# A Macaron block on one core: the seam between the first expert phase and attention

## The chip, the cores and the metric

The kernel runs on one core of one Trainium2 chip. The metric is the device time of one execution in microseconds. Before the change it is 861.62 us, the median of three runs (861.29 to 861.75).

## The reference

The input `x` has 2 x 1024 tokens of 128 numbers. Three steps follow each other, each on the layer-normalised `x`:

```python
x = x + 0.5 * ffn(layernorm(x))     # 8 experts, top 2 of 8 by a softmax router
x = x + attention(layernorm(x))     # 16 heads of 64, causal, keys and values from a latent of 128
x = x + 0.5 * ffn(layernorm(x))     # the same experts again

# ffn: for each expert e
h = layernorm(relu(xt @ W1[e] + b1[e])) * g1[e] + be1[e]      # 128 -> 512
y = layernorm(relu(h @ W2[e] + b2[e])) * g2[e] + be2[e]       # 512 -> 128
out = sum over the two chosen experts of gate * y

# attention
latent = x @ w_kv_down
k, v = split(latent @ w_kv_up)
q = x @ w_q
y = softmax(causal(q k^T / 8)) v
out = y @ w_out
```

## The kernel before, in words

`program` (L1833) keeps `X` in SBUF as 16 tiles of 128 tokens and calls three phases: `ffn_phase` with tag `f0`, `attention_phase`, `ffn_phase` with tag `f1`. Each phase opens a Block of its own, in which every engine has its own instruction stream, and the first two are each followed by a barrier of all engines, the clearing of their semaphores and another barrier (`cleanup_on_exit`). The order on each engine is written out by hand, and semaphores tie the engines together.

An expert phase routes the tokens, sorts them into 39 tiles of 128 rows, each with one expert, and runs them through a loop of 39 steps. POOL gathers the rows of each tile from DRAM with an indirect DMA (L403) and scatters the results to `y_rows` in DRAM (L408). In phase `f0` SyncE also stores the prepared weights, one piece for each step from the fourth on (`keep_piece`, L348), so that `f1` can load them. `W1` (16 KB on each partition) is read for the last time when `W1h` and `W1l` are made, before the loop.

After the loop comes the drain. SyncE waits for all scatters and reads the two results of each token back as `Yk`, in four DMAs: first half and second half of the tokens, each for k = 0 and k = 1 (L367 to L371). ScalarE loads its table for Exp and computes the gate's exponential, VectorE makes `gate` (L914 to L918). Then VectorE adds the first half to `X` by itself (L923); of the second half ScalarE multiplies k = 0 by its gate (L563), POOL multiplies k = 1 (L426), and VectorE adds both products (L932, L934). Then follows the barrier.

Attention's head (L1145 to L1825) starts by loading five weights, `wd`, `wv`, `wq`, `wk`, `wo`. VectorE measures `X` (L1768, L1771), normalises it together with ScalarE into `xn`, and then takes the largest magnitude of each weight (L1784 to L1788). ScalarE rounds the weights (`wd_h`, `wv_h`, `wqk_h`) and POOL makes their low halves (L1290 to L1294). POOL joins the maxima over the partitions with `partition_all_reduce` (L1296), from which VectorE derives all scales (L1795 to L1807). TensorE turns `xn` into `xnT` (L1614), kept as a high part (ScalarE) and a low part (VectorE, `low_of`, L1647), and computes the latent from it as three products for each quarter (`split_product`, L1432), again kept as `latT_h` and `latT_l`. Then come the first four projections (`project`, L1438), the values V, and the loop over 16 pairs of heads. VectorE runs the four `latT_l` after the scales and, through its order, the projections wait for both. POOL's later work for the head is scaling `wo` (L1299 to L1303), and its memsets of V, `fill`, `zero_rows` and `mx` stand at the beginning of its stream (L1282 to L1288).

## Time and profile before

| what | us |
|---|---|
| median of three runs | 861.62 |
| the profiled execution, its own time | 862.51 |
| its span, first to last instruction | 860.8 |
| first expert phase, until `X` is complete | 0 to 183.14 |
| from complete `X` to the first instruction of attention | 183.14 to 188.5 |
| attention's head, until the first projection starts | 188.5 to 217.57 |
| attention's projections, values and loop, until `X` is complete again | 217.57 to 693.0 |
| second expert phase | 694.3 to 860.8 |

The profile shows one execution, with the time on each engine. A timeline lists the instructions with their start and duration in us and, in square brackets, the idle time of the engine before them and what ended it. "issue" there means that the profile shows nothing that the engine waited for. Consecutive equal instructions are merged into one row with their count. SPq is the queue of SyncE, which issues DMAs.

### The profile page before, as it was taken

The numbers are of one execution on the slowest core, as the hardware profiler recorded it, in microseconds if no ns is written. First come the engines' busy times: TensorE is split into PE (matmuls) and PEld (weight loads), VectorE is DVE, ScalarE is ACT, GpSimd is POOL, SyncE is SP. The second block draws the span as 40 slices with busy tenths as digits, with TensorE's granted clock in tenths as the row PEclk, the third lists the DMA queues.
The fourth block names the chain that finished last, engine by engine and source line by source line (L and its number), as shares of the span: only waits on it lengthen the run. The fifth ranks groups of instructions, "written<-read, shape, count | busy, mean of one in ns | idle before, by whom it ended". The sixth has DMA issues, their size and how long they took to land. (4 is left out here: it accounts for less than half of the span.)

```text
span 860.8 us, 25008 instructions
## 1 busy us (share of the span) xinstructions
PE 696.7 (81%) x7181; PEld 487.2 (57%) x7181; DVE 639.6 (74%) x1947; ACT 648.3 (75%) x1251; POOL 570.1 (66%) x625
## 2 busy tenths in 40 slices
PE   4959999302889999999999999999998651999960
PEld 4437777202645666666666666666665450777740
DVE  5867788555887888778888788887887177587773
ACT  6367777424669999999999999999999640777761
POOL 3164777423208988988889888898889702477751
PEclk8769999756899999999999999999999855999995
DMA  7331334143303343343433434334342172111115
GB/s 252 97 80 36 105 112 126 49 124 92 85 1 75 87 99 75 85 99 84 101 70 85 105 84 98 69 84 110 80 91 50 31 239 97 36 51 54 50 37 154
DMA packets 91169, 76.17 MB, mean 88 GB/s; under 512 B 43491, under 2 KB 71331, under 8 KB 90726
## 3 DMA queue, kind: packets, MB, share of 16 engines
q1 hardware_dynamic: 86118, 65.21, 29.7%
q0 software_dynamic: 4992, 10.23, 4.8%
q8 instruction: 29, 0.48, 0.2%
q14 instruction: 30, 0.25, 0.1%
HBM read 24.65 MB, written 12.46 MB: 43 GB/s over the span
## 5 line engine op out<-in xcount | busy, mean ns | idle before, releaser
L1242 POOL TENSOR_TENSOR at_Pl<-at_Pf,at_Ph 128x512 f16<-128x512 f32 x288 | 331.9, 1159 | 49.4 <-ACT at_Ph L1323 46.0
L1316 ACT ACTIVATE at_Pf<-at_bank,lnscale,at_unscale 128x512 f32<-128x512 f32 x288 | 223.2, 775 | 16.4 <-PE at_bank L1479 4.4
L1323 ACT ACTIVATE at_Ph<-at_Pf 128x512 f16<-128x512 f32 x288 | 179.4, 623 | 0.0
L1667 DVE CUSTOM_DVE_ANT_0 at_mx_masked<-at_bank,maskrow 128x128 bf16<-128x128 f32 (+3 forms) x256 | 124.9, 489 | 44.4 <-PE at_bank L1457 40.4
L403 POOL DMA_INDIRECT f_xg<-x_rows,f_gat_u x78 | 83.0, 1064 | 94.3 <-DVE f_gat_u L828 71.0
L1494 PE MATMUL at_bank<-at_V,at_Ph 128*128 (+1 forms) x1152 | 140.7, 194 | 3.2 <-POOL at_Pl L1242 3.2
L1496 PE MATMUL at_bank<-at_V,at_Ph 128*128 (+1 forms) x1152 | 137.6, 194 | 0.0
L1498 PE MATMUL at_bank<-at_V,at_Pl 128*128 (+1 forms) x1152 | 136.9, 195 | 0.0
L1471 PE MATMUL at_bank<-at_QQ,at_KK 128*128 128x512 f16 (+3 forms) x384 | 126.4, 329 | 8.2 <-ACT at_Pf L1316 7.6
L1494 PEld LDWEIGHTS at_bank<-at_V,at_Ph 128*128 128x128 f16 x1152 | 109.0, 98 | 25.6 <-issue 6.5
L1475 PE MATMUL at_bank<-at_QM,at_KM 128*128 128x512 f16 (+3 forms) x384 | 122.1, 327 | 1.1 <-DVE at_QM L1701 1.1
L1457 PE MATMUL at_bank<-at_KK,at_QQ 128*128 128x512 f16 (+3 forms) x384 | 121.6, 331 | 0.8 <-DVE at_mx L1667 0.6
L408 POOL DMA_INDIRECT y_rows<-f_yo,f_sca_u x78 | 76.7, 983 | 59.4 <-DVE f_yo L886 42.9
L1496 PEld LDWEIGHTS at_bank<-at_V,at_Ph 128*128 128x128 f16 x1152 | 107.1, 97 | 14.0
L1498 PEld LDWEIGHTS at_bank<-at_V,at_Pl 128*128 128x128 f16 x1152 | 108.2, 98 | 0.0
L1671 DVE TENSOR_REDUCE at_mx<-at_bank 128x1 f32<-128x512 f32 x128 | 88.0, 687 | 9.2 <-PE at_bank L1457 7.8
L678 PE MATMUL f_bank<-f_W,f_hT 128*128 x624 | 90.8, 290 | 2.6 <-ACT f_hT L524 1.5
L890 DVE BATCH_NORM_STATS2 f_stat<-f_h 128x6 f32<-128x512 f32 x78 | 54.2, 695 | 44.5 <-ACT f_h L512 44.2
L678 PEld LDWEIGHTS f_bank<-f_W,f_hT 128*128 128x128 f32 x624 | 76.4, 193 | 16.2 <-issue 16.2
L524 ACT ACTIVATE f_hT<-f_bank 128x512 f32<-128x512 f32 x78 | 46.6, 597 | 48.4 <-PE f_bank L667 48.4
L512 ACT ACTIVATE f_h<-f_bank,f_w1un 128x512 f32<-128x512 f32 x78 | 53.6, 687 | 8.4 <-PE f_bank L660 4.6
L1457 PEld LDWEIGHTS at_bank<-at_KK,at_QQ 128*128 128x128 f16 x384 | 35.6, 98 | 40.6 <-DVE at_mx L1671 13.9
(271 smaller groups left out, 1565.5 us busy)
## 6 DMA issues: line engine op xcount, KB each, us to landing
at_KK<-at_KH SPq DMA_DIRECT2D x64, 128.0 KB, 2.4
f_Yk<-y_rows SPq DMA_DIRECT2D x8, 512.0 KB, 6.2
at_QQ<-at_QH SPq DMA_DIRECT2D x32, 128.0 KB, 2.3
at_QQ<-at_QL SPq DMA_DIRECT2D x32, 128.0 KB, 2.4
at_QM<-at_QH SPq DMA_DIRECT2D x32, 128.0 KB, 2.3
at_KM<-at_KL SPq DMA_DIRECT2D x32, 128.0 KB, 2.4
f_W<-in_L_ffn_W_dram SPq DMA_DIRECT2D x1, 2048.0 KB, 9.8
x_rows<-f_xhl SPq DMA_DIRECT2D x4, 512.0 KB, 6.3
```

Source lines behind the costliest of these rows:

```text
L678: last = pe.matmul(ps_y[par][:, 0:D], hT[:, par, ch * P:(ch + 1) * P], w2[:, bass.ds(e * (FC * D) + ch * D, D)], start=(ch == 0), stop=(ch ...
L1242: pool.tensor_tensor(Pl[:, (NC * s + t) % RP, :], Pf[:, t % RF, :], Ph[:, (NC * s + t) % RP, :], ALU.subtract).then_inc(pl_done, 1)
L1316: act.activation(Pf[:, t % RF, :], ps_st[(s + t) % RS][:, :], ACT.Exp, bias=c["lnscale"][:, 0:1], scale=unscale[:, 0:1]).then_inc(exp_done, 1)
L1323: act.activation(Ph[:, (NC * s + t) % RP, :], Pf[:, t % RF, :], ACT.Copy).then_inc(ph_done, 1)
L1457: pe.matmul(ps_mx[t % 2][:, 0:cols], QQ[g][s][:, i * P:(i + 1) * P], KK[g][s][:, k0:k0 + cols], start=True, stop=True).then_inc(mx_ps, 1)
L1471: pe.matmul(out, KK[g][s][:, j * P:(j + 1) * P], QQ[g][s][:, q0:q0 + cols], start=True, stop=False, skip_group_check=True)
L1475: last = pe.matmul(out, KM[s][:, j * P:(j + 1) * P], QM[s][:, q0:q0 + cols], start=False, stop=not diag, skip_group_check=True)
L1494: pe.matmul(out, Ph[:, r, b:b + P], V[:, bass.ds(at + HS, HS + 1)], start=(Q, j) in OPENS and i == q0 // P, stop=False, skip_group_check=True)
L1496: pe.matmul(out[:, 0:HS], Ph[:, r, b:b + P], V[:, bass.ds(at, HS)], start=False, stop=False, skip_group_check=True)
L1498: last = pe.matmul(out, Pl[:, r, b:b + P], V[:, bass.ds(at + HS, HS + 1)], start=False, stop=t + 1 == DONE_AT[Q], skip_group_check=True)
L1667: dve.tensor_tensor_reduce(out=mx_masked[:, t % 2, 0:cols], in0=ps_mx[t % 2][:, 0:cols], in1=c["maskrow"][:, 512 - cols:512], scale=1.0, s ...
L1671: dve.tensor_reduce(mx[:, k0 // 512, i:i + 1], ps_mx[t % 2][:, 0:cols], AX.X, ALU.max).then_inc(mx_done, 1)
```

## The change

The first expert phase and attention become one Block; the barriers and the clearing between them go, and the semaphores of both are cleared after attention. The tiles of attention are laid out anew so that the five weights lie where `W1` was, the roundings of the weights where `W1h`, `W1l` and `W2` were, and `Yk` where `xnT_l` and `latT_h` will be.

- SyncE issues the five weight loads after its last stored piece, inside the expert loop, and then the reading of `Yk`.
- In the drain ScalarE does, in this order: Exp for the gate, a new wait for the stored pieces, the rounding of the weights, a small Sqrt that has the table loaded, and its product on `Yk`.
- VectorE makes the gates, takes the five maxima, adds the first half to `X`, measures it, adds the second half, and then normalises the first half, measures the second, and goes on by halves.
- POOL makes two low halves, does the all-reduce, its product on `Yk`, the other two low halves, and then the memsets.
- TensorE turns and projects the first half to the latent before it turns the second.
- The scales are split: those for q and k come first (`scale_done` 1), the others behind them (`scale_done` 2), both after the `latT_l`.

The second expert phase keeps its own drain. The squares of `W1` in the preparation are written to `lo1h` instead of `Yk`.

```diff
         @block.sync
         def _(sp):
+            sp.wait_ge(ffn["w1l_done"], E)
             sp.dma_start(wd[:, :], w["w_kv_down"]).then_inc(w_in, 16)
...
             sp.dma_start(wo.rearrange("p (h d) -> p h d", d=D), w["w_out"].rearrange("(h p) d -> p h d", p=P)).then_inc(w_in, 16)
+            for buf in range(XB):
+                sp.wait_ge(ffn["y_stored"][buf], 16 * len(range(buf, NS, XB)))
+            for half in range(2):
+                for k in range(K):
+                    src = y_rows[k * TOK:(k + 1) * TOK, :].rearrange("(t p) d -> p t d", p=P)
+                    sp.dma_start(Yk[k][:, halves[half], :], src[:, halves[half], :]).then_inc(yk_loaded[half][k], 16)
...
         @block.gpsimd
         def _(pool):
+            pool.wait_ge(wh_done, 2)
+            pool.tensor_tensor(wd_l[:, :], wd[:, :], wd_h[:, :].bitcast(FP32), ALU.subtract).then_inc(wl_done, 1)
+            pool.tensor_tensor(wv_l[:, :], wv, wv_h[:, :].bitcast(FP32), ALU.subtract).then_inc(wl_done, 1)
+            pool.wait_ge(wmax_done, 1)
+            pool.partition_all_reduce(wmax_all[:, :], wmax[:, :], P, bass.bass_isa.ReduceOp.max).then_inc(wmax_red, 1)
+            pool.wait_ge(gates_done, 1)
+            pool.wait_ge(yk_loaded[1][1], 16)
+            pool.tensor_tensor(Yk[1][:, halves[1], :], Yk[1][:, halves[1], :],
+                               gate[:, 1, halves[1]].unsqueeze(2).to_broadcast([P, HALF, D]), ALU.mult).then_inc(share[1], 1)
+            for part, whole in enumerate((wq, wk)):
+                pool.wait_ge(wh_done, 3 + part)
+                pool.tensor_tensor(wqk_l[:, part, :], whole[:, :], wqk_h[:, part, :].bitcast(FP32), ALU.subtract).then_inc(wl_done, 1)
             pool.memset(V[:, :].rearrange("p (x v) -> p x v", v=VC)[:, :, VC - 1:VC], 1.0).then_inc(ones_done, 1)
...
-            pool.wait_ge(scale_done, 1)
-            pool.wait_ge(w_in, 80)
+            pool.wait_ge(scale_done, 2)
...
         @block.scalar
         def _(act):
...
+            act.wait_ge(ffn["gap_done"], 1)
+            act.activation(ex[:, :], gden[:, :], ACT.Exp).then_inc(ex_done, 1)
             act.wait_ge(w_in, 80)
+            act.wait_ge(ffn["kept_stored"], 16 * (2 + 3 * E))
             act.activation(wd_h[:, :], wd[:, :], ACT.Copy).then_inc(wh_done, 1)
             act.activation(wv_h[:, :], wv, ACT.Copy).then_inc(wh_done, 1)
             for part, whole in enumerate((wq, wk)):
                 act.activation(wqk_h[:, part, :], whole[:, :], ACT.Copy).then_inc(wh_done, 1)
...
+            act.activation(warm[:, :], c["eps"][:, 0:1], ACT.Sqrt)
+            act.wait_ge(gates_done, 1)
+            act.wait_ge(yk_loaded[1][0], 16)
+            for t in range(HALF, NT):
+                last = act.activation(Yk[0][:, t, :], Yk[0][:, t, :], ACT.Copy, scale=gate[:, 0, t:t + 1])
+            last.then_inc(share[0], 1)
...
+            deviation(0)
+            normal(0)
+            high_xnT(0)
+            high_xnT(1)
+            deviation(1)
+            normal(1)
+            high_latT(0)
+            high_latT(1)
+            high_xnT(2)
+            high_xnT(3)
+            high_latT(2)
+            high_latT(3)
...
         @block.tensor
         def _(pe):
...
+            turn_xn(0)
+            pe.wait_ge(wl_done, 2)
+            latent(0)
+            latent(1)
+            turn_xn(1)
+            latent(2)
+            latent(3)
...
+            dve.wait_ge(gates_done, 1)
+
+            for k in range(K):
+                dve.wait_ge(yk_loaded[0][k], 16)
+                for t in range(HALF):
+                    last = dve.scalar_tensor_tensor(out=X[:, t, :], in0=Yk[k][:, t, :], scalar=gate[:, k, t:t + 1],
+                                                    in1=X[:, t, :], op0=ALU.mult, op1=ALU.add)
+                link(last)
+            measure(0)
+
+            ts = halves[1]
+            dve.wait_ge(share[0], 1)
+            link(dve.tensor_tensor(X[:, ts, :], X[:, ts, :], Yk[0][:, ts, :], ALU.add))
+            dve.wait_ge(share[1], 1)
+            link(dve.tensor_tensor(X[:, ts, :], X[:, ts, :], Yk[1][:, ts, :], ALU.add))
+            normal(0)
+            measure(1)
+            low_of(dve, xnT_l, xnT_h, 0, xnT_high, xnT_done)
+            low_of(dve, xnT_l, xnT_h, 1, xnT_high, xnT_done)
+            normal(1)
+            low_of(dve, latT_l, latT_h, 0, lat_high, lat_done)
+            low_of(dve, latT_l, latT_h, 1, lat_high, lat_done)
+            low_of(dve, xnT_l, xnT_h, 2, xnT_high, xnT_done)
+            low_of(dve, xnT_l, xnT_h, 3, xnT_high, xnT_done)
+            low_of(dve, latT_l, latT_h, 2, lat_high, lat_done)
+            low_of(dve, latT_l, latT_h, 3, lat_high, lat_done)
...
         with nc.cleanup_on_exit():
-            ffn_phase(nc, "f0", c, w, X, scratch, x_in=x, x_out=out if phases == "f" else None)
...
+                ffn = ffn_phase(nc, "f0", c, w, X, gates, scratch, block, x_in=x)
+                attention_phase(nc, c, dict(w_kv_down=w_kv_down, w_kv_up=w_kv_up, w_q=w_q, w_out=w_out), X, gates, wd,
+                                scratch["y"], block, ffn)
```

## Rows read from the trace of the kernel before

**Rows 1.** Page, part 1: busy us, share of the span, instructions of each engine.

```profile
PE 696.7 (81%) x7181; PEld 487.2 (57%) x7181; DVE 639.6 (74%) x1947; ACT 648.3 (75%) x1251; POOL 570.1 (66%) x625
```

**Rows 2.** Timeline, PE, 162 to 220: start, duration, engine, line, instruction, idle before.

```profile
202.29 3.30 PE L1614 MATMUL at_bank<-ident,at_xn 128*128 128x128 f32 x16 [42.70 <-ACT at_xn L1409]
...
206.12 0.40 PE L1434 MATMUL at_bank<-at_xnT_h,at_wd_h 128*128 128x512 f32 x1
...
206.82 0.39 PE L1434 MATMUL at_bank<-at_xnT_h,at_wd_h 128*128 128x512 f32 x1
...
217.57 0.80 PE L1434 MATMUL at_bank<-at_xnT_h,at_wp_h 128*128 128x512 f32 x1 [9.19 <-DVE at_latT_l L1651]
...
219.02 0.63 PE L1434 MATMUL at_bank<-at_xnT_h,at_wp_h 128*128 128x512 f32 x1
```

**Rows 3.** Timeline, POOL, 150 to 225, the same columns.

```profile
166.64 0.97 POOL L408 DMA_INDIRECT y_rows<-f_yo,f_sca_u  x1 [0.30 <-issue]
178.90 1.90 POOL L426 TENSOR_TENSOR f_Yk<-f_Yk,f_gate 128x1024 f32<-128x1024 f32 x1 [11.29 <-DMA f_Yk<-y_rows]
...
204.31 2.39 POOL L1294 TENSOR_TENSOR at_wqk_l<-at_wk,at_wqk_h 128x1024 fp32r<-128x1024 f32 x1
212.22 0.39 POOL L1296 PARTITION_ALL_REDUCE at_wmax_all<-at_wmax  x1 [5.53 <-issue]
219.55 2.85 POOL L1299 TENSOR_SCALAR at_Pf<-at_Pf,at_woscale 128x1024 f32<-128x1024 f32 x1 [6.94 <-issue]
```

**Rows 4.** Timeline, DVE, 150 to 225.

```profile
166.00 0.17 DVE L917 TENSOR_TENSOR f_gate<-f_gate,f_ex 128x16 f32<-128x16 f32 x1
173.32 4.42 DVE L923 SCALAR_TENSOR_TENSOR X<-f_Yk,f_gate,X 128x128 f32<-128x128 f32 x16 [7.15 <-DMA f_Yk<-y_rows]
179.64 2.23 DVE L932 TENSOR_TENSOR X<-X,f_Yk 128x1024 f32<-128x1024 f32 x1 [1.90 <-ACT f_Yk L563]
181.91 1.23 DVE L934 TENSOR_TENSOR X<-X,f_Yk 128x1024 f32<-128x1024 f32 x1
188.58 1.65 DVE L1768 BATCH_NORM_STATS2 at_stats<-X 128x6 f32<-128x128 f32 x8 [5.44 <-PEq L1856]
190.26 0.64 DVE L1771 BATCH_NORM_AGGREGATE at_mv<-at_stats 128x2 f32<-128x6 f32 x8
...
193.31 1.37 DVE L1780 TENSOR_SCALAR at_xn<-X,at_mv,at_rstd 128x128 f32<-128x128 f32 x5
...
202.02 1.22 DVE L1788 TENSOR_REDUCE at_wmax<-at_Pf 128x1 f32<-128x1024 f32 x1
...
215.04 2.48 DVE L1651 TENSOR_TENSOR at_latT_l<-at_bank,at_latT_h 128x512 fp32r<-128x512 f32 x4
```

**Rows 5.** Waits of SyncE, 160 to 240: us in total, times, longest.

```profile
SPq L104 <- PEq L104: 13.9, 1, 13.9
...
SPq L1856 <- PEq L1856: 1.0, 1, 1.0
```

**Rows 6.** Timeline, SyncE, 120 to 150 us.

```profile
122.75 18.40 SPq L357 DMA_DIRECT2D w2c_kept<-f_W  x8
```

**Rows 7.** Timeline, ACT, 150 to 225.

```profile
177.17 2.44 ACT L563 ACTIVATE f_Yk<-f_Yk,f_gate 128x128 f32<-128x128 f32 x8 [11.70 <-DMA f_Yk<-y_rows]
188.54 1.28 ACT L1400 ACT_TABLE_LOAD   x1 [8.93 <-PEq L1856]
...
200.04 1.04 ACT L1405 ACTIVATE at_wqk_h<-at_wk 128x1024 fp32r<-128x1024 f32 x1
...
203.44 0.60 ACT L1414 ACTIVATE at_xnT_h<-at_bank 128x512 fp32r<-128x512 f32 x1
```

**Rows 8.** Windows: PE, PEld, DVE, ACT, POOL busy, granted clock, DMA share, GB/s.

```profile
215.00:218.00 3.00, 0.43 (x1) 0.43 (x2) 2.52 (x5) 0.00 (x0) 0.00 (x0) 0.50 0.00 0
```

**Rows 9.** DMA, 360 to 600 us: packets and queues.

```profile
DMA packets 33120, 21.25 MB, mean 89 GB/s; under 512 B 21600, under 2 KB 26208, under 8 KB 33120
...
q1 hardware_dynamic: 33120, 21.25, 39.1%
```

More of the change, by code:

```diff
@@ L91, with ffn_phase @@
 CONSTANTS_MADE = 29
-def ffn_phase(nc, tag, c, w, X, scratch, x_in=None, x_out=None):
+def ffn_phase(nc, tag, c, w, X, gates, scratch, block, x_in=None, x_out=None):
     FP16 = mybir.dt.float16
@@ L556, in _ @@
                 step(i, i % XB)
-            act.wait_ge(gap_done, 1)
-            act.activation(ex[:, :], gden[:, :], ACT.Exp).then_inc(ex_done, 1)
-            act.wait_ge(gates_done, 1)
-            act.wait_ge(yk_loaded[1][0], 16)
-            for t in range(HALF, NT):
-                last = act.activation(Yk[:, 0, t, :], Yk[:, 0, t, :], ACT.Copy, scale=gate[:, 0, t:t + 1])
-            last.then_inc(share[0], 1)
+            if x_out is not None:
+                act.wait_ge(gap_done, 1)
+                act.activation(ex[:, :], gden[:, :], ACT.Exp).then_inc(ex_done, 1)
+                act.wait_ge(gates_done, 1)
+                act.wait_ge(yk_loaded[1][0], 16)
+                for t in range(HALF, NT):
+                    last = act.activation(Yk[:, 0, t, :], Yk[:, 0, t, :], ACT.Copy, scale=gate[:, 0, t:t + 1])
+                last.then_inc(share[0], 1)
         @block.tensor
@@ L982, in wait, with attention_phase @@
         eng.wait_ge(semaphore, value)
-def attention_phase(nc, c, w, X):
+def attention_phase(nc, c, w, X, gates, wd, y_rows, block, ffn):
     F32R = mybir.dt.float32r
@@ L995, in sem, with soon @@
             return nc.alloc_semaphore(name=f"at_{name}")
+        gate, gden, ex = gates
+        wq = sb("wq", [P, NH * HS])
+        wk = sb("wk", [P, NH * HS])
+        yp = sb("yp", [P, QT, P])
+        Pf = sb("Pf", [P, RF, 512])
+        wqk_h = sb("wqk_h", [P, 2, NP * P], F32R)
+        wqk_l = sb("wqk_l", [P, 2, NP * P], F32R)
+        with ExitStack() as early:
+            def soon(name, shape, dt=FP32):
+                return early.enter_context(nc.sbuf_tensor(f"at_{name}", shape, dt))
+            stats = soon("stats", [P, NT, 6])
+            mv = soon("mv", [P, NT, 2])
+            negmean = soon("negmean", [P, NT])
+            std = soon("std", [P, NT])
+            rstd = soon("rstd", [P, NT])
+            warm = soon("warm", [P, 1])
+            wd_h = soon("wd_h", [P, P], F32R)
+            wd_l = soon("wd_l", [P, P], F32R)
+            wv_h = soon("wv_h", [P, NH * HS], F32R)
+            wv_l = soon("wv_l", [P, NH * HS], F32R)
+        Ph = sb("Ph", [P, RP, 512], FP16)
+        Pl = sb("Pl", [P, RP, 512], FP16)
+        V = sb("V", [P, NB * 2 * QT * VC], FP16)
         xnT_h = sb("xnT_h", [P, TOK], F32R)
+        with nc.sbuf_tensor("at_Yk1", [P, NT, D], FP32) as Yk1:
+            pass
         xnT_l = sb("xnT_l", [P, TOK], F32R)
+        with nc.sbuf_tensor("at_Yk0", [P, NT, D], FP32) as Yk0:
+            pass
         latT_h = sb("latT_h", [P, TOK], F32R)
+        Yk = [Yk0, Yk1]
         with nc.sbuf_tensor("at_xn", [P, NT, D], FP32) as xn:
@@ L1124, in attention_phase @@
         y_own = sem("y_own")
+        yk_loaded = [[sem(f"yk_loaded{half}{k}") for k in range(K)] for half in range(2)]
+        ex_done = sem("ex_done")
+        gates_done = sem("gates_done")
+        share = [sem(f"share{k}") for k in range(K)]
+        x_new = sem("x_new")
         FIRST_MAX_AT = range(2 * NT - 2 * NM - 1, 2 * NT - 1, 2)
-        block = ctx.enter_context(nc.Block())
         HALF = NT // 2
@@ L1405, in _, with deviation, normal @@
                 act.activation(wqk_h[:, part, :], whole[:, :], ACT.Copy).then_inc(wh_done, 1)
-            for n in range(2):
+            act.activation(warm[:, :], c["eps"][:, 0:1], ACT.Sqrt)
+            act.wait_ge(gates_done, 1)
+            act.wait_ge(yk_loaded[1][0], 16)
+            for t in range(HALF, NT):
+                last = act.activation(Yk[0][:, t, :], Yk[0][:, t, :], ACT.Copy, scale=gate[:, 0, t:t + 1])
+            last.then_inc(share[0], 1)
+            def deviation(n):
+                act.wait_ge(measured_x, n + 1)
+                act.activation(std[:, halves[n]], mv[:, halves[n], 1], ACT.Sqrt, bias=c["eps"][:, 0:1]).then_inc(std_done, 1)
+            def normal(n):
                 act.wait_ge(scales_done, n + 1)
@@ L1772, in _, with normal @@
                 last.then_inc(measured_x, 1)
-            for n in range(2):
-                ts = slice(n * HALF, n * HALF + HALF)
+            def normal(n):
+                ts = halves[n]
                 dve.wait_ge(std_done, n + 1)
```

237 lines of the change are left out of this document (99 added, 138 removed).

## The prediction

> **What bounds the kernel now.** I read the page first. No engine is busy for the whole span, and the change touches neither the attention loop nor the expert loops, so the shares of the whole page say only that TensorE leads elsewhere [rows 1]. The place that matters is the seam between the first expert phase and attention, read on each engine's timeline from 160 to 220 us. TensorE computes nothing between the last expert product and 202.29 [rows 2], and from then on only in bursts until the first projection at 217.57. After that projection everything is a chain that the change leaves alone, so the time of the change is how much earlier the first projection (L1448, by way of `split_product`) starts.
>
> Followed back from 217.57 in the timelines: the four `latT_l` subtractions end at 217.52, they stand on VectorE behind the scales, and these behind POOL's all-reduce, which ends at 212.61 [rows 3, 4]. POOL stands still for 5.53 us before that reduce, though its last operand had long been ready, and before it lie its four low halves of the weights, the last ending at 206.70 [rows 3]. The weights themselves are only issued after the barrier and the reductions end at 203.24 [rows 4]. In front of all this is a gap: X is complete at 183.14 and the next instruction of any engine starts at 188.5 [rows 4]. From complete X to the first projection it is 217.57 - 183.14 = 34.4 us.
>
> **The gap at the barrier.** SyncE waited 13.9 us at the first barrier (L104), from the end of its Yk issues at 173.3, so until 187.2, and only 1.0 us at the second one, behind the clearing of the semaphores [rows 5]. Of the 5.4 us, some 4 pass before the clearing. What is late there the trace does not say. The edit removes both barriers and the clearing. I take all 5.4 us as gone; the bound on the other side is that 4.1 of them belong to VectorE's own path and stay (a rival below). The clearing of both phases' semaphores now comes behind attention; as the stretch with a clearing cost at most 1.0 us, I put nought, bound +1.
>
> **Weights in the loop.** SyncE's last stored piece is issued at 122.75 + 18.40 = 141.2 us [rows 6]; the five loads follow it, about 2.3 us of issue. ScalarE and VectorE want them after 166, so they have over 20 us; beside them run only scatters, of which VectorE may be four tiles behind. Cost nought; were the cover missing, every us past 166 would go onto POOL's chain below. Stores of kept pieces end well before too, so ScalarE's new wait for them costs nothing.
>
> **ScalarE and VectorE in the drain.** ScalarE rounds the weights after its Exp: a small one and three of about 1.0 us [rows 7], then a table load of 1.28 us for Sqrt [rows 7], done by about 170.3, while its Yk half starts only at 177.17 [rows 7]. VectorE has the gates at 166.17 and then the reductions: four of 1.22 us and a short one, done at about 171.5; its first Yk half starts at 173.32 [rows 4]. Both are covered by the reading of Yk, with 7 and 1.8 us to spare. It is worth what they cost in today's seam.
>
> **POOL in the drain, the term that decides.** POOL's order becomes: last scatter (ends 167.61), two low halves (0.4 and 2.4 us, with 0.3 between: until 170.7), all-reduce, then the product on its half of Yk, the two other low halves, then the memsets. The reduce brings its two standstills along: 5.53 us before it and 6.94 us between it and the next instruction, of which the trace before shows only 2.5 us as a wait for the scales [rows 3]. I take both whole, since the row behind it started 4.4 us after its wait was met. So the reduce runs at 170.7 + 5.53 = 176.2 to 176.6, and POOL's Yk product starts at 176.6 + 6.94 = 183.5 and not at 178.90, ending at 185.4 instead of 180.80 [rows 3]. If the second standstill is 4.4 us from the moment the operands are there, it is 178.9 + 4.4 = 183.3, the same. Bounds: no second standstill (start 178.9, 4.6 earlier), and a first one that is stretched by the reading of Yk to its end at 178.9 (2.7 later).
>
> The GPSIMD Engine Reference of the Trainium skill (2.1, Instruction dispatch) has a rule that bears on this: the first call to a freshly loaded kernel of POOL pays about 6 us with nothing in the profile to show for it. The standstill before the reduce agrees. The page names no cost behind it; by the page alone the Yk product would not be late at all, which is rival B.
>
> **Who waits for that.** VectorE has finished its first half of X at 177.74 (16 products in 4.42 us), measures that half (1.65 + 0.64 us, until 180.1) and adds ScalarE's share. That add took 2.23 us today while the same add behind it took 1.23; today it overlapped POOL's product from 179.64 to 180.80 [rows 3, 4]. With POOL standing still it should take 1.23. Then VectorE waits for POOL until 185.4, and `normal(0)` and everything after it are queued behind this wait, though the first half is ready.
>
> At 185.4 POOL goes straight on with `wqk_l`, 2.39 us each [rows 3]. VectorE's last add reads two SBUF tiles. In the overlap above, 1.16 us of it cost VectorE 2.23 - 1.23 = 1.0 us, so it did next to nothing until POOL had ended. I apply this: the add waits until 187.8 and ends at 189.0, POOL starts the second `wqk_l` at once, and the small `negmean` operation, again with two SBUF inputs, waits for its end: 191.4. The cost is 4.4 us against an undisturbed VectorE; bounds 0 and 4.4 plus 1 to 3 if the memsets behind also stop the `xn` operations.
>
> The Trainium skill's SBUF — State Buffer (SBUF: two separate sides) says the same as a rule that speaks against this change: VectorE with two SBUF inputs and a reading GpSimd instruction exclude each other for the whole instruction, the first to start holding the port pair. By it the sum has the 4.4 us; by a mere sharing of bandwidth it would have about half.
>
> **From there to the projection.** `negmean` done at 191.5, five `xn` operations 1.37 us: 192.9. Then second half measured, 2.3: 195.2. Two `xnT_l` (about 0.7 each with its release; four such, the `latT_l`, took 2.48 together [rows 4]): 196.6. Normalisation of the second half, 0.4 and 1.37: 198.4. Its transposes reach ScalarE after 203.44 - 202.29 = 1.15 us for the first four [rows 2, 7] and 3.30 / 4, about 0.85, for the next: 200.4. Copy 0.6 and low half 0.7: 201.7. The third latent product has run meanwhile, the fourth follows. At half clock a product takes 219.02 - 217.57 = 1.45 us; at full clock 206.82 - 206.12 = 0.70 [rows 2]. With TensorE idle in between I take the half clock, granted 0.50 from 215 to 218 [rows 8]. Product until 203.6, copy and its release 0.8, low half 0.7: 205.1 us. The qk scales need five operations of VectorE after it, about 1.0 us, less than the 1.75 us until ScalarE wants them. The `wqk_l` end at 191.4, so the loads of `wp` land by 195, and the memsets end at 195.3, 8 us before the stacks are filled: both covered.
>
> **Sum.** First projection at 205.1 instead of 217.57: 12.5 us less. In parts: X complete at 189.0, 5.8 later; from there 16.1 us instead of 34.4, 18.3 less. The profiled execution took 862.51 us in all and its span 860.8; it becomes 850.0. The median of the runs is 861.62, 0.9 lower, so I predict 849.1 us.
>
> **The rivals.** A, the forecast: 849.1, chance 0.45; it holds within about 2.5 us for the copies and clocks that I have only chained.
>
> B, POOL's second standstill is not paid in the drain: its product ends at 180.8, everything behind is 4.6 us earlier, 844.5. For it: today's standstill has a wait in it. Against it: 4.4 us of it lie behind that wait. 0.15.
>
> C, VectorE is not held up by POOL after the share: 4.4 us earlier, 844.7. Against it are the 2.23 us of the one add. 0.10.
>
> D, a second loss in the new block: the first standstill runs on under the reading of Yk (2.7), or the 4.1 us before the barrier are VectorE's own, or the memsets stop `xn`: 849.1 + 4.1 = 853.2. For it: 4 us in the seam are unexplained. 0.22.
>
> E, the change doesn't do what it says: the weights arrive after 166 or are rounded only after Yk. With the rounding back behind ScalarE's Yk half, which ends at 179.6, POOL's two low halves start at about 181 instead of 168, all of the 12.5 us is lost again, 862. Against it the 20 us of cover. 0.03.
>
> F, slower than before: the code in front of attention's loop is shorter, and a loop that lies otherwise in the instruction memory has to be fetched again on each trip. The place is TensorE's `Fori`, 7 trips of two pairs. At the 4.1 us of the unexplained stall for each trip it is 28.7 - 12.5 = 16.2 more: 877.8. It decides from 12.5 / 7 = 1.8 us a trip. Against it: from 360 to 600 us all 33120 packets are those of the kernel's own queue, none of an instruction queue [rows 9]. The Trainium skill's Runtime: NRT & Kernel Launch (Instruction fetch mechanics) says that a taken branch to a target outside the window fetches before going on; this loop shows no such fetch today. 0.05.
>
> **Range and chances.** A, B, C and D hold 0.92; with the trims at the ends 843.5 to 855.0 holds eight in ten. What a measurement of this kernel can tell from no change is about 0.2%, 1.7 us. A to D are faster, and so is the part of F under 1.8 us a trip: faster 0.93. Same 0.03 (E), slower 0.04 (the rest of F).
>
> **What the profile after would show.** Right: no start of all engines together between 183 and 200; POOL's all-reduce at about 176 and its Yk product at about 183.5; VectorE's last add starting or stretching to 187.8; first projection at 205; attention's loop as long as before. Wrong, if the Yk product starts at 179 (B), if the last add takes 1.2 us right after the share (C), or if an idle stretch of 4 us on VectorE has no releaser (D). A loop that takes longer for each pair would turn the sign (F).

## The result, and the profile after

Twenty runs of each kernel on one chip give 864.38 us before (861.29 to 868.47) and 859.13 us after (854.41 to 862.26): a ratio of 0.994, with a 95% interval of 0.9923 to 0.9958, or 5.2 us less. A second set of ten runs of the changed kernel, below, gives 0.9927 (0.9897 to 0.9957). The forecast was 12.5 us less, 849.1 us; its range, 843.5 to 855.0, doesn't hold the result. The direction was right and the size was off by more than half.

The profiled execution after took 858.87 us, with a span of 857.0. First the busy time of each engine, from the page; it answers to [rows 1] and says as little as that did:

```profile
PE 702.5 (82%) x7181; PEld 486.5 (57%) x7181; DVE 645.4 (75%) x1947; ACT 648.5 (76%) x1252; POOL 567.7 (66%) x625
```

Cut at four places, the two executions differ as follows. A place that every trace shows and the change leaves alone is the end of the last `yo` of the expert loop, at 165.41 before and 169.48 after.

| stretch | before | after | difference |
|---|---|---|---|
| start to the first `yo` | 73.53 | 77.52 | +4.0 |
| first to last `yo`: the expert loop, with the weight loads in it after the change | 91.88 | 91.96 | +0.1 |
| seam: end of the last `yo` to the first projection | 52.16 | 43.45 | -8.7 |
| first projection to complete `X` | 475.44 | 475.27 | -0.2 |
| complete `X` to the second expert phase | 1.30 | 2.21 | +0.9 |
| second expert phase | 166.49 | 166.59 | +0.1 |

The first row and the seam also differ between two profiles of one kernel, as the experiments show.

So the shortfall has two halves. The seam gave 8.7 and not 12.5. And the kernel is longer at two places that the forecast had at nought, the preparation ahead of the loop and the barrier behind attention.

The seam first. POOL's timeline after, 164 to 222 us (start, duration, engine, line, instruction, idle before); it answers to [rows 3]:

```profile
172.11 2.36 POOL L1297 TENSOR_TENSOR at_wv_l<-at_yp,at_wv_h 128x1024 fp32r<-128x1024 f32 x1
183.28 0.39 POOL L1299 PARTITION_ALL_REDUCE at_wmax_all<-at_wmax  x1 [8.82 <-DMA at_Yk<-y_rows]
190.31 1.89 POOL L1302 TENSOR_TENSOR at_Yk<-at_Yk,gate 128x1024 f32<-128x1024 f32 x1 [6.63 <-issue]
192.17 2.33 POOL L1306 TENSOR_TENSOR at_wqk_l<-at_wq,at_wqk_h 128x1024 fp32r<-128x1024 f32 x1
194.47 3.31 POOL L1306 TENSOR_TENSOR at_wqk_l<-at_wk,at_wqk_h 128x1024 fp32r<-128x1024 f32 x1
197.72 1.23 POOL L1307 MEMSET at_V<- 128x256 f16 x1
...
200.78 1.08 POOL L1311 MEMSET at_zero_rows<- 64x1024 f16 x1
```

Both standstills of the reduce came along. The second one is 6.63, the 6.94 of [rows 3] within 0.3. The first one is 8.82 and not 5.53, so the product on `Yk` ends 22.7 us after the last `yo` where the forecast has 20.0. About 1.0 us of the 8.82 is a plain wait: POOL's `wv_l` ends at 174.47, and the reduce needs VectorE's last maximum, which ends at 175.45 (first line below). VectorE's timeline after, 169 to 216 us; it answers to [rows 4]:

```profile
174.23 1.22 DVE L1843 TENSOR_REDUCE at_wmax<-at_Pf 128x1 f32<-128x1024 f32 x1
177.30 4.41 DVE L1850 SCALAR_TENSOR_TENSOR X<-at_Yk,gate,X 128x128 f32<-128x128 f32 x16 [1.85 <-DMA at_Yk<-y_rows]
...
183.98 1.19 DVE L1857 TENSOR_TENSOR X<-X,at_Yk 128x1024 f32<-128x1024 f32 x1
192.30 3.28 DVE L1859 TENSOR_TENSOR X<-X,at_Yk 128x1024 f32<-128x1024 f32 x1 [7.12 <-POOL at_Yk L1302]
195.62 0.20 DVE L1826 RECIPROCAL at_rstd<-at_std 128x8 f32<-128x8 f32 x1
195.85 1.95 DVE L1827 SCALAR_TENSOR_TENSOR at_negmean<-at_mv,at_rstd 128x8 f32<-128x8 f32 x1
197.72 4.22 DVE L1830 TENSOR_SCALAR at_xn<-X,at_mv,at_rstd 128x128 f32<-128x128 f32 x5
201.15 1.63 DVE L1817 BATCH_NORM_STATS2 at_stats<-X 128x6 f32<-128x128 f32 x8
```

The first add, beside an idle POOL, takes 1.19. The second takes 3.28: it ends 1.1 us after the first `wqk_l` (194.50). Then it is POOL that waits: the second `wqk_l` takes 3.31, ending at 197.8 and 2.2 us after the add, as if it had begun there. The small `negmean` ends with it, 1.95 where the undisturbed one takes 0.17. At last the five `xn` operations take 4.22 beside the memsets, against 1.37 in [rows 4]; the next operation starts 3.43 after the first of them.

TensorE's timeline after, 200 to 219 us; it answers to [rows 2]. The first latent product is at half the clock (0.50 granted from 204.6 to 207.3), the projection at the full one (1.00 from 212.9 to 214.5): a product of three matmuls takes 212.93 to 213.73, 0.80, where [rows 2] has 1.45.

```profile
204.68 0.77 PE L1475 MATMUL at_bank<-at_xnT_h,at_wd_h 128*128 128x512 f32 x1 [0.65 <-DVE at_xnT_l L1700]
...
212.93 0.50 PE L1475 MATMUL at_bank<-at_xnT_h,at_wp_h 128*128 128x512 f32 x1 [1.41 <-DVE at_latT_l L1700]
213.26 0.40 PE L1476 MATMUL at_bank<-at_xnT_l,at_wp_h 128*128 128x512 f32 x1
...
213.73 0.40 PE L1475 MATMUL at_bank<-at_xnT_h,at_wp_h 128*128 128x512 f32 x1
```

### The profile page after: what moved, and what is told of

It is laid out like the page before. It is cut to its first block and busy times, and to the rows that moved or that the text cites. A ratio compares the mean times of both kernels' runs of the same rounds, so it can differ in the third digit from the quotient of the medians.

```text
span 857.0 us, 24986 instructions
## 1 busy us (share of the span) xinstructions
PE 702.5 (82%) x7181; PEld 486.5 (57%) x7181; DVE 645.4 (75%) x1947; ACT 648.5 (76%) x1252; POOL 567.7 (66%) x625
## 5 line engine op out<-in xcount | busy, mean ns | idle before, releaser
L1331 ACT ACTIVATE at_Pf<-at_bank,lnscale,at_unscale 128x512 f32<-128x512 f32 x288 | 223.0, 774 | 15.7 <-PE at_bank L1520 5.3
L396 POOL DMA_INDIRECT f_xg<-x_rows,f_gat_u x78 | 79.6, 1021 | 103.6 <-DVE f_gat_u L823 73.2
L1537 PEld LDWEIGHTS at_bank<-at_V,at_Ph 128*128 128x128 f16 x1152 | 107.1, 97 | 13.8
```

Source lines behind the costliest of these rows:

```text
L1331: act.activation(Pf[:, t % RF, :], ps_st[(s + t) % RS][:, :], ACT.Exp, bias=c["lnscale"][:, 0:1], scale=unscale[:, 0:1]).then_inc(exp_done, 1)
L1537: pe.matmul(out[:, 0:HS], Ph[:, r, b:b + P], V[:, bass.ds(at, HS)], start=False, stop=False, skip_group_check=True)
```

## The experiments

Twelve runs follow, two of them repeats of the two kernels. GpSimd is another name of POOL. "Seam" stands for the stretch from the end of the last `yo` to the first projection.

**The changed kernel again.**

> The changed kernel once more, beside the kernel before on the same chip. In the two traces at hand the seam gives 9.3 us (from the last tile of the expert loop to the first V product: 57.3 before, 48.0 after), attention's loop and the barrier behind it give back 1.3, and the preparation ahead of the expert loop runs 4.1 us longer, with TensorE at half clock from 39 to 51 us where it ran at full clock before. Theory P (the preparation's clock is drawn anew in each execution and has nothing to do with the change): the time ratio is that of the seam less the barrier, 0.99 to 0.992 (7 to 9 us), and the profile's first expert tile lies anywhere between 73.5 and 77.5. Rival Q (the change itself makes the preparation slower, by its placement of tiles): the first tile is again at 77.5 and the ratio is 0.994 to 0.996.

Measured: 859.04 us, ratio 0.9927 (0.9897 to 0.9957). Its trace has the reduce's first standstill at 8.68, the second at 7.02, and a seam of 44.95. First `yo` at 75.45, so the preparation took 2.1 us less than in the other execution of the same kernel. TensorE's timeline, 200 to 219 us, has the reason for most of the 1.5 us by which the seam is longer:

```profile
212.27 0.80 PE L1475 MATMUL at_bank<-at_xnT_h,at_wp_h 128*128 128x512 f32 x1 [1.41 <-DVE at_latT_l L1700]
```

The last two latent products and the projection run at half the clock (0.50 granted from 207.9 to 210.8), where the first profile has 1.00. From the measuring of the second half to the projection it is 13.03 in place of 11.78, so 1.25 us of a seam depend on this clock, and seams have to be compared at the same one. The kernel before has half the clock at its first projection in both of its profiles.

**The reduce behind the product and the low halves.** This kernel and the next two change only POOL's order and waits in the new block.

```diff
-            pool.wait_ge(wmax_done, 1)
-            pool.partition_all_reduce(wmax_all[:, :], wmax[:, :], P, bass.bass_isa.ReduceOp.max).then_inc(wmax_red, 1)
             pool.wait_ge(gates_done, 1)
...
             pool.memset(mx[:, 1, 0:QT // 2], 2 * NEG).then_inc(filled, 1)
+            pool.wait_ge(wmax_done, 1)
+            pool.partition_all_reduce(wmax_all[:, :], wmax[:, :], P, bass.bass_isa.ReduceOp.max).then_inc(wmax_red, 1)
```

> The changed kernel with POOL's all-reduce moved behind its Yk product, its low halves and its memsets; nothing else. Theory 1 (the reduce carries two standstills onto the path to X, the first stretched from 5.5 to 8.8 us by the reading of Yk): POOL's Yk product starts when Yk is there, some 7.6 us earlier against the last tile, the standstill before the reduce is 5.5 us again, and the kernel is about 7 us faster than the changed kernel. Rival (something else on POOL is late, the reading of Yk itself): the product starts at the same distance from the last tile as now, 20.8 us, and the time is unchanged.

Measured: 851.95 us, ratio 0.9858 (0.9826 to 0.989), seam 37.02. POOL's timeline, 166 to 190 and 195 to 235 us:

```profile
179.97 1.90 POOL L1300 TENSOR_TENSOR at_Yk<-at_Yk,gate 128x1024 f32<-128x1024 f32 x1 [8.28 <-DMA at_Yk<-y_rows]
...
198.09 0.39 POOL L1312 PARTITION_ALL_REDUCE at_wmax_all<-at_wmax  x1 [5.47 <-issue]
```

The product on `Yk` starts when its operand lands, 13.3 us after the last `yo` in place of 20.8. The reduce has 5.47 in front of it again, the 5.53 of [rows 3]. Five profiles have the reduce where the change puts it, with 8.2 to 8.8 in front of it, and in all of them it waits 1.0 us for the maxima and then has the reading of `Yk` beside it. Counted from the maxima, 7.2 to 7.8 are left, and the reduce starts 13.2 to 13.8 us after the last `yo`, when or just after the reading of `Yk` ends (13.2 to 13.6 where the product stands there). That the reading stretches the rest fits this, but no run takes away the reading or the wait alone. VectorE's `negmean` (1.95) and `xn` (4.22) are as slow as after the change.

**The reduce where the change has it, and POOL kept away from VectorE.**

```diff
+            pool.wait_ge(xn2_done, 1)
             for part, whole in enumerate((wq, wk)):
...
+            pool.wait_ge(xn2_done, 2)
             pool.memset(V[:, :].rearrange("p (x v) -> p x v", v=VC)[:, :, VC - 1:VC], 1.0).then_inc(ones_done, 1)
```

> The changed kernel, but POOL begins the low halves of wq and wk only when VectorE has finished the xn of the first half, and its memsets when it has finished that of the second. Theory 2 (VectorE is held up by POOL over a shared way to SBUF): the last add takes 1.2 us instead of 3.28, the small negmean operation 0.2 instead of 1.95, the five xn operations 1.4 instead of 4.2, the first projection is 6 to 6.7 us earlier against the last tile, and the kernel as much faster than the changed one. Rival (these operations are long for a reason of their own, such as tiles that lie otherwise in SBUF than before): their durations stay 3.3, 1.95 and 4.2 and the time is the same or, for POOL's later work, up to 1 us longer.

Measured: 852.4 us, ratio 0.9849 (0.9819 to 0.9878), seam 39.41. That is 4.0 less than in the first profile of the changed kernel and 5.5 less than in the second, which has half the clock at the latent products and the projection, as this one has. VectorE's timeline, 184 to 204 us:

```profile
193.03 1.22 DVE L1861 TENSOR_TENSOR X<-X,at_Yk 128x1024 f32<-128x1024 f32 x1 [7.77 <-POOL at_Yk L1302]
194.28 0.20 DVE L1828 RECIPROCAL at_rstd<-at_std 128x8 f32<-128x8 f32 x1
194.52 0.17 DVE L1829 SCALAR_TENSOR_TENSOR at_negmean<-at_mv,at_rstd 128x8 f32<-128x8 f32 x1
194.61 1.36 DVE L1832 TENSOR_SCALAR at_xn<-X,at_mv,at_rstd 128x128 f32<-128x128 f32 x5
```

All three durations are back at what an undisturbed VectorE takes. From the start of the add to the measuring of the second half, at 195.89, it is 2.86 where the changed kernel has 8.85, so 6.0 less. Against the second profile the seam shows 5.5 of them, since the product on `Yk` starts 0.3 later here; the first profile's clock hides another 1.3. The second `negmean` now meets the second `wqk_l` (1.21 at 199.56), which costs the seam next to nothing. POOL's timeline, 170 to 212 us, has both standstills:

```profile
182.89 0.39 POOL L1299 PARTITION_ALL_REDUCE at_wmax_all<-at_wmax  x1 [8.28 <-DMA at_Yk<-y_rows]
191.04 1.89 POOL L1302 TENSOR_TENSOR at_Yk<-at_Yk,gate 128x1024 f32<-128x1024 f32 x1 [7.75 <-issue]
```

**Both.** The reduce stands between the `wqk_l` and the memsets, with the two waits.

> Both edits, with the reduce behind the low halves and ahead of the memsets. If both theories hold and the losses add up, the first projection is 13 to 14 us earlier against the last tile than in the changed kernel, and the time against the kernel before is 18 to 21 us less (ratio 0.976 to 0.979). If one of the losses only hides the other, it is no better than the better of the two single edits. A new bound that could show: the scales wait for the reduce, at most 1 us.

Measured: 847.81 us, ratio 0.9797 (0.9765 to 0.983), seam 30.97. The two losses are different ones and add up: 43.45 less 6.4 and less 5.5 would be 31.5, and it is 31.0 (the clock at the projection is the full one, as in the first profile of the changed kernel). The seam is 12.5 shorter where 13 to 14 were expected. From the first projection to complete `X`, however, it took 479.44 and not 475. TensorE's timeline has the place; the first product of scores waits for a copy of the keys, and the products behind it are slow (0.77 in place of 0.5; the granted clock is 0.75 from 208 to 212, after 1.00 from 200 to 208):

```profile
209.98 0.28 PE L1500 MATMUL at_bank<-at_KK,at_QQ 128*128 128x128 f16 x1 [2.36 <-DMA at_KK<-at_KH]
210.02 0.77 PE L1477 MATMUL at_bank<-at_wv_h,at_latT_h 128*128 128x512 f32 x1
```

**The memsets into POOL's idle time.** The five memsets of the kernel above stand ahead of the product on `Yk`, behind `wv_l`.

> v3_both with the five memsets of GpSimd moved ahead of its Yk product, into its idle time from 171 to 179. In v3_both they ended at 200.3, the copies of queries and keys stood behind the loads from fill and zero_rows in the DMA queue, the first score product waited 2.4 us for them and the clock fell to half: from the first V product to the end of attention it took 474.9 us, and 470 to 471 in the other profiles. Theory: with the memsets by 176 this gives the 4 us back, 470.5 again, with a seam as long as v3_both (31.0): about 843.5, ratio 0.976. Rival 1, the wait is for something else (the reduce now runs alone, the DMA for the copies takes as long): 847.5 as v3_both. Rival 2, the memsets beside the maxima and the first Yk products stop VectorE for up to 4 us: 851.

Measured: 846.32 us, ratio 0.9775 (0.9744 to 0.9807). The wait is gone: the first score product starts 5.6 us after the first product of the values, as in the kernel before (5.6; the kernel above had 8.1), and the stretch behind the projection is 476.06, 3.4 less. Of this the time shows little. The seam is 32.34, 1.4 longer than with both edits, with half the clock at the last latent products again; the medians are 1.5 us apart, within the intervals, and 843.5 was expected. VectorE's maxima beside the memsets take 1.22 as ever. POOL's timeline, 160 to 235 us, ends the memsets 4.4 us ahead of the `Yk` that the product waits for:

```profile
177.93 0.09 POOL L1303 MEMSET at_mx<- 128x4 f32 x1
182.39 1.90 POOL L1306 TENSOR_TENSOR at_Yk<-at_Yk,gate 128x1024 f32<-128x1024 f32 x1 [4.37 <-DMA at_Yk<-y_rows]
```

**What was late at the first barrier.** In the kernel before, VectorE takes POOL's half of the product.

```diff
-            pool.tensor_tensor(Yk[:, 1, ts, :], Yk[:, 1, ts, :],
-                               gate[:, 1, ts].unsqueeze(2).to_broadcast([P, HALF, D]),
-                               ALU.mult).then_inc(share[1], 1)
...
-            dve.wait_ge(share[1], 1)
-            dve.tensor_tensor(X[:, ts, :], X[:, ts, :], Yk[:, 1, ts, :], ALU.add).then_inc(x_new, 1)
+            dve.wait_ge(yk_loaded[1][1], 16)
+            for t in range(HALF, NT):
+                last = dve.scalar_tensor_tensor(out=X[:, t, :], in0=Yk[:, 1, t, :], scalar=gate[:, 1, t:t + 1],
+                                                in1=X[:, t, :], op0=ALU.mult, op1=ALU.add)
+            last.then_inc(x_new, 1)
```

> The kernel before, where VectorE does GpSimd's half of the Yk product in the first expert phase (eight operations of 0.28 in place of the add), so that GpSimd's last work in front of the first barrier is its last scatter at 167. Theory G, GpSimd is what came late to the barrier: the gap from complete X to the first operation of attention falls from 5.44 to about 1.3, and the time by about 4 us less what VectorE has more (0 to 1): ratio 0.995 to 0.997. Theory V, the 4 us belong to VectorE or to the barrier itself: the gap stays at 5.4 and the ratio is 1.000 to 1.001. A GpSimd standstill that only begins with its next instruction would also leave the gap as it is.

Measured: 859.09 us, ratio 0.9938 (0.9914 to 0.9961), seam 48.40. VectorE's and POOL's timelines, 160 to 200 us:

```profile
180.39 2.19 DVE L937 SCALAR_TENSOR_TENSOR X<-f_Yk,f_gate,X 128x128 f32<-128x128 f32 x8
184.18 1.65 DVE L1776 BATCH_NORM_STATS2 at_stats<-X 128x6 f32<-128x128 f32 x8 [1.60 <-PEq L1864]
```

```profile
184.14 1.23 POOL L1290 MEMSET at_V<- 128x256 f16 x1 [17.06 <-POOLq L1864]
```

The gap is 1.60 in place of the 5.44 of [rows 4]. It was POOL that came late, and by about 3.8 us. If the 1.60 are what the barrier takes when nobody is late, POOL arrived at 188.58 - 1.60 = 187.0, some 6 us after the end of its product at 180.80 [rows 3]; that is an estimate. What it does in that time no row shows. This one small edit of the kernel before is worth as much as the whole change.

**The kernel before again, and its semaphores.**

> The kernel before, unchanged, for a second profile of it. The question is the start of the expert loop: the first gathered tile is scattered (first f_yo) at 73.53 in the profile before, and at 77.52, 75.45, 74.38, 77.75 and 73.56 in five profiles of kernels with the change. Theory P, the preparation in front of the loop is as long in both kernels and only TensorE's clock in it differs from execution to execution: the first f_yo here may lie anywhere from 73.5 to 78, and the seam (end of the last f_yo to the first projection) is 52.2 again. Theory Q, the change itself makes the preparation 2 us longer on average: here 73.5 within 0.3.

Measured: 865.79 us, ratio 0.9997 (0.9969 to 1.0025), first `yo` at 76.22, seam 52.68. So without any edit the first `yo` moves by 2.7 us between two executions of this kernel, and 73.5 within 0.3, which the second theory wanted, did not come.

> The kernel before, with 100 semaphores more allocated in the attention phase, which nothing uses. The gap between the last X of attention and the first operation of the second expert phase is 1.30 in the profile before, and 2.20 in every profile with the change, where the semaphores of both phases are cleared there. If the number of semaphores cleared is the cause, the gap grows here from 1.30 to about 2.2. If it is something else in the one block (the number of instructions, the engines' order), it stays 1.30. The first barrier's gap of 5.44 isn't touched by this edit.

Measured: 863.83 us, ratio 0.9993 (0.9967 to 1.002). VectorE's timelines at the start of the second expert phase, first of this kernel, then of the changed one:

```profile
696.56 1.65 DVE L727 BATCH_NORM_STATS2 f_stats<-X 128x6 f32<-128x128 f32 x8 [1.99 <-PEq L1861]
```

```profile
690.41 1.65 DVE L722 BATCH_NORM_STATS2 f_stats<-X 128x6 f32<-128x128 f32 x8 [2.21 <-PEq L1935]
```

A hundred semaphores more turn 1.30 into 1.99. The change has about ninety more to clear there, mostly those of the first expert phase, so some 0.6 of its 0.9 are theirs; the gap was expected at 2.2 here, and the rest isn't accounted for. First `yo` at 71.43, the earliest of all. This profile also has 479.20 from the first projection to complete `X`, 2.6 to 3.8 us more than the other profiles of the kernel before and its variants, for which I have no reason.

**The preparation.** By now the first `yo` stood at 73.53, 76.22, 71.43 and 72.86 with the old memory plan (72.86 in the kernel with the idle POOL) and at 77.52, 75.45, 74.38, 77.75, 73.56 and 76.56 with the new one. Something systematic lies in it, beside a spread. It shows in the first 30 us: the load of `W2` lands 15.2 to 15.7 us after its issue with the old plan and 16.9 to 17.1 with the new one, and TensorE's first folded product, which waits for rows that come behind `W2`, starts 1.3 us later. In the old plan `W2` begins at a byte address that 256 divides, in the new one 32 bytes short of one.

```diff
+        lead = sb("lead", [P, 8])
         W2 = sb("W2", [P, E * FC, D])
+        rest = sb("rest", [P, 8])
```

> The changed kernel with an unused tile of 32 bytes in front of W2 and another behind it, nothing else. In the four profiles of kernels with the memory plan of before, W2 begins at a multiple of 64 bytes and its load of 2 MB in pieces of 512 bytes lands 15.2 to 15.7 us after its issue; in the six with the new plan it begins 32 bytes off and lands after 16.9 to 17.1, the small rows of b1 land behind it, and the first folded product of TensorE starts at 22.97 to 23.46 in place of 21.48 to 22.06. Theory L, the 32 bytes are the reason: W2 lands after 15.7 or less here and the first folded product starts at 21.5 to 22.1. Theory N, something else of the new plan (W1 or post elsewhere, the Square into lo1h) is: 16.9 or more and 23 or later. The total is expected 1.2 us or somewhat more below the changed kernel under L, within what one round can tell.

> The kernel before, with only the place changed to which ScalarE writes the squares of W1: lo1h (2 bytes an element) in place of Yk (4 bytes), as the change has it. Under theory L (the place of W2 delays its load) nothing changes: W2 lands 15.2 to 15.7 us after its issue, the first folded product starts at 21.5 to 22.1. If the squares are what slows the loads, 16.9 and 23.1.

With 24 in place of 8 in the first line `W2` begins at a multiple of 64 that 128 doesn't divide:

> The changed kernel with W2 moved by 96 bytes, so that it begins at a multiple of 64 but not of 128 or 256 bytes. In the kernel before, and in a_align, where its load landed 15.2 to 16.1 us after the issue, W2 began at a multiple of 256; in the changed kernel, where it landed after 16.9 to 17.1, it began 32 bytes short of one. If what counts is the boundary of 64 bytes, W2 lands after 15.9 or so and the first folded product of TensorE starts at 22.2. If it is the one of 256 bytes (or 128), it lands after 16.9 or more, and the first folded product starts at 23.1; something between says that both count.

Transfers of the first 30 us, the load of `W2` (KB of a piece, median us from issue to landing), of the kernel before, the changed one, the first edit (`W2` at a multiple of 256), the last (of 64 alone), and the kernel before with the squares in `lo1h`:

```profile
f_W<-in_L_ffn_W_dram SPq DMA_DIRECT2D x1, 0.5 KB, 15.7
```

```profile
f_W<-in_L_ffn_W_dram SPq DMA_DIRECT2D x1, 0.5 KB, 16.9
```

```profile
f_W<-in_L_ffn_W_dram SPq DMA_DIRECT2D x1, 0.5 KB, 16.1
```

```profile
f_W<-in_L_ffn_W_dram SPq DMA_DIRECT2D x1, 0.5 KB, 16.9
```

```profile
f_W<-in_L_ffn_W_dram SPq DMA_DIRECT2D x1, 0.5 KB, 15.9
```

And the first folded product on TensorE in the changed kernel and in the first edit, 14 to 27 us:

```profile
23.11 2.05 PE L589 MATMUL f_bank<-f_W,f_center 128*128 128x512 f32 x2 [2.02 <-DMA f_rows<-f_b1part]
```

```profile
22.27 2.04 PE L591 MATMUL f_bank<-f_W,f_center 128*128 128x512 f32 x2 [1.08 <-DMA f_rows<-f_b1part]
```

With `W2` at a multiple of 64 alone it is 23.07, and with the squares in `lo1h` 22.16. So the place of `W2` is the cause, the squares are not, and 64 bytes are not enough. (The two edits also push every tile behind `W2` back, by 64 and by 128 bytes. With the first the load lands after 16.1, a little more than the 15.7 expected.) Whether 128 would do wasn't tried. The medians are 857.2 (0.9916, 0.9886 to 0.9947), 863.02 (0.9996, 0.9972 to 1.002) and 857.75 (0.9899, 0.986 to 0.9939); a difference of one microsecond can't be read from them, the timelines carry the verdict.

The rest of the spread is TensorE's clock. Windows from 39 to 52 us (busy PE, PEld, DVE, ACT, POOL, then the granted clock, DMA share, GB/s), where it folds `W1`, of the changed kernel and of the one with both edits, both with the new plan:

```profile
39.00:52.00 13.00, 13.00 (x24) 3.54 (x25) 10.47 (x31) 5.45 (x9) 8.51 (x7) 0.53 0.49 105
```

```profile
39.00:52.00 13.00, 8.51 (x26) 2.53 (x26) 10.36 (x31) 10.66 (x22) 8.46 (x6) 0.91 0.47 104
```

At 0.53, near 1.2 GHz, the first `yo` is at 77.52, at 0.91, near 2.4 GHz, at 73.56. The kernel before has 0.85 (73.53), and 0.59 (76.22) when profiled again. The changed kernel has 0.65 (75.45) when profiled again. So the clock in that stretch differs between executions of one kernel, and in the seven profiles with `W2` off a multiple of 256 the first `yo` comes exactly in the order of this clock, from 0.91 (73.56) to 0.52 (77.75). Whether the new plan's later start also makes the lower clock likelier is left open.

**All of it together.** The version with the early memsets, with `W1`, `W1h`, `W1l`, `W2` and `post` moved as well, each by 32 bytes or more (`W2` to a multiple of 256).

> v4_memsets_early with W1, W1h, W1l, W2 and post all moved by 32 bytes, to multiples of 64. Under theory L the first folded product starts by 22.1 or earlier, and the time is 1.2 us or up to 2.5 (the clock of the folded products behind it decides the rest) below v4_memsets_early: ratio 0.9750 to 0.9765 where that had 0.9775. Under theory N the ratio is 0.9775 again.

Measured: 844.79 us, ratio 0.9779 (0.9744 to 0.9815), first folded product at 22.07, first `yo` at 72.81, seam 31.10, profiled span 839.9. Within the intervals it is as fast as the version without the moves; by the medians it is the fastest, 18 us under the kernel before, which ran beside it (862.94), and 14 under the change, which ran apart. The 1.2 to 2.5 us that were expected of the moves can't be read from it: the ratio was to be 0.9750 to 0.9765 and is 0.9779, with both inside the interval.

## Why the prediction was wrong, step by step

The direction and the mechanisms on the list were right. Three terms failed: POOL's first standstill, put at 5.5 us, measured 7.8 with a wait of 1.0 in front of it; VectorE's `xn` beside the memsets, put at nothing in the sum, cost 2.1 us; and the preparation, which had no term at all, is at least 1.3 us longer.

**The gap at the barrier: right.** All 5.4 us are gone, VectorE goes from one phase to the next without a stop. The possibility that 4.1 of them are VectorE's own falls with the idle POOL, which takes 3.8 away.

**Weights in the loop: right.** The loop takes 91.96 against 91.88, and the weights are there when ScalarE and VectorE want them.

**POOL in the drain: the mechanism was right and a term was mis-sized.** The step said that "the reduce brings its two standstills along: 5.53 us before it and 6.94 us". They measured 8.82 and 6.63 (8.2 to 8.7 and 6.7 to 7.8 in four more profiles). The bound of 2.7, a first standstill that lasts to the end of the reading of `Yk`, came: 2.7 us at the product's end. Two things lie in it. The step began the standstill at 170.7, at POOL's last low half, though its own count has VectorE's maxima, which the reduce needs, done at about 171.5; this wait measured 1.0 us. The rest, 7.8 us from the maxima where 5.5 was put, goes with the reading of `Yk`; that the reading is its cause is likely and not isolated. The reduce moved behind the product shows the price of the place, 6.4 us of the seam and 7 us of the time.

The GPSIMD Engine Reference of the Trainium skill (2.1, Instruction dispatch) gives about 6 us for the first call to a freshly loaded kernel. The undisturbed standstills of 5.47 to 5.67 us before the reduce agree with it; the ones beside the reading of `Yk`, 7.2 to 7.8 without the wait, and the 6.6 to 7.8 behind the reduce, are more than it says.

**VectorE behind POOL: right for the add, wrong for the end.** I had the add end at 189.0 and `negmean` at 191.4, 3.6 and 6.0 us after POOL's product; they ended 3.4 and 5.6 after it. But "bounds 0 and 4.4 plus 1 to 3 if the memsets behind also stop the `xn` operations" had the case in its bound and not in the sum: they do, 4.22 against 1.37, and the operation behind them starts 3.43 after the first in place of 1.28, 2.1 us later. At the end of the second half's measuring the shortfall is 4.2 us (34.0 after the last `yo`, forecast 29.8).

The Trainium skill's SBUF — State Buffer (SBUF: two separate sides) tells the two cases apart. It has two-input operations of VectorE shut out only by a GpSimd operation that reads SBUF, and operations in a two-port mode by any. The trace agrees: the maxima, and the adds where POOL stood still, were not slower, the add and `negmean` were slow beside `wqk_l` (3.28 and 1.95), the one-input `xn` beside memsets that read nothing (4.22). That `xn` runs in a two-port mode is read from its delay; no row names the mode. I had used the first half of the rule and left the second as a bound.

**The rest of the chain: nearly right, in part by luck.** From the second half measured to the projection I had 9.9 us and it took 9.5; the projection is at 43.45 after the last `yo`, forecast 39.7. But the 9.9 assumed half the clock for the latent products, and this profile had the full one for the last of them. The second profile, with half the clock, took 10.7, so as I had reckoned it the stretch was 0.8 us short.

**The clearing: its price was in the bound and not in the sum.** I put nought, bound +1; it is 0.9, of which the semaphores, at 0.7 for a hundred, explain some 0.6.

**Not on the list at all: the preparation.** The diff moves tiles in SBUF, and I read it as costing nothing, without a sentence on it. Its direct price is 1.3 us, the start of the first folded product. With the clock behind it, which differs from execution to execution, the first `yo` was 2.7 us later on average (75.9 of six profiles of kernels with the new plan against 73.2 of five with the old one, with a spread of 4 to 5 us in each; how much of the other 1.4 belongs to the change isn't settled).

The sum, against the -12.5: +2.7 for the first standstill and the wait in it, +2.1 for `xn` beside the memsets, less 1.1 won at small places of the chain (0.6 of it ahead of `xn`, 0.4 behind the measuring, where the clock helped), make the seam's -8.7. With +0.9 at the second barrier and +1.3 to +2.7 in the preparation it is -5.1 to -6.5, and -5.2 was measured.

The rivals: B (no second standstill) and C (VectorE not held up) are refuted by the rows above. D had the right kind, a second loss in the new block, but took one where two came together. F, the loop fetched again, did not come: 475.27 against 475.44. The range was too narrow because it took the bounds of the unknown costs one at a time, though nothing said that they exclude each other.

## What to carry to other kernels

When work is moved into another engine's stretch, price each operation twice, alone and beside the very neighbour it will have, and put a bound into the sum when the neighbour is known. Keep a GpSimd reduce, with its standstills of some 6 us on both sides, out of the way of a product that others wait for; the same work in another order gave 7 us. And when a diff moves SBUF tiles, look at the addresses of those that a large DMA with short pieces fills.

## What the runs showed of the hardware

- A load of 2 MB in pieces of 512 bytes into tiles that begin at a multiple of 256 bytes landed after 15.2 to 16.1 us; at 32 bytes before such a multiple, or at 64 after one, after 16.9 to 17.1. Between 14 us and its landing the transfers moved up to 385 GB/s in the kernel before, and at most 319 with `W2` in its new place.
- The Trainium skill's DMA: Bandwidth & Descriptors (How a descriptor splits into AXI transactions) says that a read that doesn't begin at a 256-byte boundary fetches from the boundary below it. Here it is the written side that was off, which the page doesn't speak of; the measured cost points the same way.
- GpSimd came late to a barrier, by 3.8 us and by the estimate above some 6 us after its last product, with nothing in the profile in between. In the new block the same product is followed at once by the next operation.
- VectorE and GpSimd blocked each other in both directions: an add waited for `wqk_l` (1.22 to 3.28 us), and the next `wqk_l` waited for the add (2.36 to 3.31 us).
- Clearing a hundred semaphores more at a barrier took 0.7 us.
